# One-hot lookups in a DLRM tower: comparison numbers moved to PSUM, picks brought forward, one table split between two kinds of lookup

### What does this kernel compute?

```python
e = jnp.stack([tbl_0[ids[:, 0]], ..., tbl_26[ids[:, 26]]], axis=1)   # (2048, 27, 128)
dot = jnp.einsum('bnd,bmd->bnm', e, e)
z = dot.reshape(2048, 27 * 27)[:, idx]       # the 351 pairs i < j
h = jnp.concatenate([z, dense_ctx], axis=1)  # (2048, 367)
h = jnp.maximum(h @ W_top1 + b_top1, 0.0)    # 512
h = jnp.maximum(h @ W_top2 + b_top2, 0.0)    # 256
y = h @ W_top3                               # (2048, 1)
```

### Which lines change?

- The row numbers that VectorE compares the ids with are copied once by ScalarE from SBUF (`row_of`) to a bank of PSUM (`numbers`), and the comparisons read them there. The bank was `zturn`'s; the turned pairs now go through `layer`, the bank of the dense layers, with waits to match.
- The tenth table (1250 rows) is picked in units 1, 3, 5 and 7, and gathered by indirect DMA in units 0, 2, 4 and 6, which have 18 gathers in each tile.
- All nine tables of unit 0 are picked ahead of the loop over the tiles, and tile 0 is turned after the seventh of them. In the loop, tile n does the picks of the next unit instead of those half a unit ahead.
- The two halves of the dot products of a tile stand one step apart at other places of the step order; the picked rows are placed into `eT` in two copies; and the dense layers' pieces move by one step.

```diff
+
+LAST_IN = (1, 3, 5, 7)
 GATHERED = [f for f in range(FEATURES) if f not in PICKED]
 NP, NG = len(PICKED), len(GATHERED)
-ORDER = GATHERED + PICKED
+
...
+PICKS = [(u, k) for u in range(UNITS) for k in range(NP) if k < NP - 1 or u in LAST_IN]
 BUNCHES = 2
 BUNCH = max(CHUNKS) // BUNCHES
-PER_TILE = NP * BUNCHES // UNIT_TILES
-EARLY = NP // 2 * BUNCHES
-BEFORE_DOTS = 4
+BUNCHES_IN_ALL = BUNCHES * len(PICKS)
+FIRST_PICK = [sum(1 for v, _ in PICKS if v < u) for u in range(UNITS + 1)]
 RING = 3
 ID_SLOTS = 4
 RAW = 4
+TURN_EARLY = 6
+
+
+def bunches_in(n):
+
+    u = n // UNIT_TILES + 1
+    if u >= UNITS:
+        return (0,) * 5
+    both = BUNCHES * (FIRST_PICK[u + 1] - FIRST_PICK[u])
+    mine = both // 2 if n % UNIT_TILES else both - both // 2
+    return tuple((mine + 4 - j) // 5 for j in range(5))
+
...
-BANKFULS = [GATHERED[a:a + PER_BANK] for a in range(0, NG, PER_BANK)]
-NB = len(BANKFULS)
+NB = -(-(NG + 1) // PER_BANK)
+
+
+def gathered_in(n):
+
+    return GATHERED if n // UNIT_TILES in LAST_IN else GATHERED + PICKED[-1:]
+
+
+def bank_of(n, j):
+
+    return j * PER_BANK, min(PER_BANK, len(gathered_in(n)) - j * PER_BANK)
+
+
+def gathers_until(n, j):
+
+    return sum(bank_of(m, j)[1] for m in range(n % 2, n + 1, 2))
...
-        zturn = pb("zturn")
+
+        numbers = pb("numbers")
...
-            u, k, part = i // (NP * BUNCHES), i // BUNCHES % NP, i % BUNCHES
+            (u, k), part = PICKS[i // BUNCHES], i % BUNCHES
...
-        BUNCHES_IN_ALL = UNITS * NP * BUNCHES
+        def results_before(n):
+
+            if n == TILES - 1:
+                return MLP * (WHOLE + 1)
+            if n == TILES - 2:
+                return MLP * WHOLE
+            return max(0, MLP * ((n + 1) // 2 - 1) + (H1C if n % 2 == 0 else 0))
+
+        all_tables = tables | {PICKED[-1]: picked_tables[-1].rearrange("p (c d) -> (p c) d", d=DIM)}
...
-                for a, f in enumerate(GATHERED):
+                for a, f in enumerate(gathered_in(n)):
                     if n >= 2 and a % PER_BANK == 0:
                         pool.wait_ge(turned_filled, NB * (n - 2) + a // PER_BANK + 1)
                     pool.indirect_dma_start(
-                        rows[:, n % 2, a, :], None, tables[f],
+                        rows[:, n % 2, a, :], None, all_tables[f],
                         bass.IndirectOffsetOnAxis(ap=index[:, n, f:f + 1].bitcast(U32), axis=0),
...
-            def place_picked(n):
+            def place_picked(n, part):
                 u, t = n // UNIT_TILES, n % UNIT_TILES
-                if n >= 2:
+                if n >= 2 and part == 0:
                     act.wait_ge(dots_filled, 2 * (n - 1))
-                act.wait_ge(pick_copied, NP * (u + 1))
-                nc.scalar.copy(eT[:, n % 2, :, NG:FEATURES],
-                               pickedT[:, u % 2, :, t * TILE:(t + 1) * TILE].rearrange("p f b -> p b f"))\
+                if part == 0:
+                    act.wait_ge(pick_copied, FIRST_PICK[u + 1])
+                at, to = ((0 if u in LAST_IN else 1), NP // 2) if part == 0 else (NP // 2, NP)
+                nc.scalar.copy(eT[:, n % 2, :, NG + at:NG + to],
+                               pickedT[:, u % 2, at:to, t * TILE:(t + 1) * TILE].rearrange("p f b -> p b f"))\
                   .then_inc(picked_placed, 1)
...
                 nc.scalar.copy(zT[0:PAIRS, :, at:at + TILE],
-                               zturn[0:PAIRS, 0:PARTS * TILE].rearrange("p (a b) -> p a b", a=PARTS))\
+                               layer[0:PAIRS, 0:PARTS * TILE].rearrange("p (a b) -> p a b", a=PARTS))\
                   .then_inc(zT_copied, 1)
...
-            act.wait_ge(dots_cleared, 1)
-            nc.scalar.copy(ys[:, 0, 0:1], dots[0:1, 0, 0:1]).then_inc(table_in, 1)
-            for k in range(NP // 2):
-                split_high(k)
-                if k > 0:
-                    copy_picks(BUNCHES)
-            copy_picks(BUNCHES)
-            split_high(NP // 2)
-            split_high(NP // 2 + 1)
-
+            act.wait_ge(row_of_loaded, 16)
+            nc.scalar.copy(numbers[:, 0:ALL], row_of[:, :]).then_inc(numbers_ready, 1)
+            split_high(0)
+            split_high(1)
+            for k in range(FIRST_PICK[1]):
+                if k + 2 < NP:
+                    split_high(k + 2)
+                copy_picks(BUNCHES)
+                if k == TURN_EARLY:
+                    for j in range(NB):
+                        copy_turned(0, j)
+            act.wait_ge(weights_loaded, 16 * (PARTS + 4))
+            place_picked(0, 0)
+            place_picked(0, 1)
...
                     ids_of[:, at % ID_SLOTS, :].unsqueeze(1).to_broadcast([128, n, UNIT]),
-                    row_of[:, chunks.start:chunks.stop].unsqueeze(2).to_broadcast([128, n, UNIT]),
+                    numbers[:, chunks.start:chunks.stop].unsqueeze(2).to_broadcast([128, n, UNIT]),
                     ALU.is_equal).then_inc(onehot_ready, 1)
...
                 split_low(k)
-
-            at = NP * BUNCHES
+            used = BUNCHES * FIRST_PICK[1]
             for n in range(TILES):
-                upto = min(EARLY + PER_TILE * (n + 1) + BEFORE_DOTS + RING - 1, BUNCHES_IN_ALL)
-                while at < upto:
+
+                used += sum(bunches_in(n))
+                more = sum(bunches_in(n + 1)[0:2]) if n + 1 < TILES else 0
+                while at < min(used + more + RING - 1, BUNCHES_IN_ALL):
                     one_hots(at)
                     at += 1
                 regroup(n)
@@ -448,10 +479,10 @@
...
                 if n >= 1:
                     pe.wait_ge(zT_copied, n)
+                if results_before(n) > 0:
+                    pe.wait_ge(layer_copied, results_before(n))
                 for part in range(PARTS):
                     src = packed[:, part * ANCHORS:(part + 1) * ANCHORS, :].rearrange("p i k -> p (i k)")
-                    op = nc.tensor.transpose(zturn[0:PAIRS, part * TILE:(part + 1) * TILE], src, ident[:, :])
+                    op = nc.tensor.transpose(layer[0:PAIRS, part * TILE:(part + 1) * TILE], src, ident[:, :])
                 op.then_inc(zturn_filled, 1)
 
...
                         pe.wait_ge(layer_copied, result)
+                    if m == H1C and trip < WHOLE - 1:
+                        pe.wait_ge(zT_copied, t1 + 1)
                 else:
...
-            picks(EARLY)
             pe.wait_ge(ident_loaded, 16)
+            for k in range(FIRST_PICK[1]):
+                picks(BUNCHES)
+                if k == TURN_EARLY:
+                    for j in range(NB):
+                        turn_rows(0, j)
+            pe.wait_ge(weights_loaded, 16 * (PARTS + 4))
             for n in range(TILES - 1):
-                u = n // 2 - 1
-                turn_rows(n, 0)
-                picks(2)
-                if n % 2 == 1 and u >= 0:
-                    dense_layer(u, 1)
-                elif u >= 1:
-                    dense_layer(u - 1, 5)
-                turn_rows(n, 1)
-                if n >= 1:
-                    dot_products(n - 1, 0)
-                picks(2)
-                if n % 2 == 1 and u >= 0:
+                u, b = n // 2 - 1, bunches_in(n)
+                if n > 0:
+                    turn_rows(n, 0)
+                picks(b[0])
+                if u >= 0 and n % 2:
                     dense_layer(u, 2)
                 elif u >= 1:
                     dense_layer(u - 1, 6)
-                turn_rows(n, 2)
-                if n >= 1:
+                if n > 0:
+                    dot_products(n - 1, 0)
+                    turn_rows(n, 1)
+                picks(b[1])
+                if u >= 0 and n % 2:
+                    dense_layer(u, 3)
+                if n > 0:
                     dot_products(n - 1, 1)
-                picks(2)
-                if n % 2 == 1 and u >= 0:
-                    dense_layer(u, 3)
-                turn_rows(n, 3)
-                picks(2)
-                if n == 0:
-                    pe.wait_ge(weights_loaded, 16 * (PARTS + 4))
-                else:
+                    turn_rows(n, 2)
+                picks(b[2])
+                if n > 0:
+                    turn_rows(n, 3)
+                picks(b[3])
+                if n > 0:
                     turn_pairs(n - 1)
-                if n % 2 == 1 and u >= 0:
-                    dense_layer(u, 4)
-                turn_rows(n, 4)
-                picks(2)
-                if n % 2 == 0 and u >= 0:
-                    dense_layer(u, 0)
+                if u >= 0:
+                    dense_layer(u, 4 if n % 2 else 0)
+                if n > 0:
+                    turn_rows(n, 4)
+                picks(b[4])
+                if u >= 0:
+                    dense_layer(u, 5 if n % 2 else 1)
             n, u = TILES - 1, WHOLE - 1
+            dot_products(n - 1, 0)
             turn_rows(n, 0)
-            dense_layer(u, 1)
             dense_layer(u, 2)
-            dot_products(n - 1, 0)
+            dense_layer(u, 3)
```

(182 more changed lines are left out.)

6 lines of the change are left out of this document (2 added, 4 removed).

### What did one profiled run look like?

How to read it: one execution, slowest core, us unless ns; L and a number is a source line. 1 busy time by engine, 2 the same in 40 slices (tenths; PEclk the granted TensorE clock), 3 DMA queues, 4 the chain that set the end, 5 groups by cost and what they waited for, 6 DMA issues and landing times.

```text
span 440.0 us, 13589 instructions
## 1 busy us (share of the span) xinstructions
PE 364.3 (83%) x6156; PEld 324.5 (74%) x6156; DVE 232.7 (53%) x203; ACT 170.2 (39%) x283; POOL 319.2 (73%) x276
## 2 busy tenths in 40 slices
PE   1778679779889997979899797997899699987747
PEld 1767669768869897768788697886878489776636
DVE  4779939662739373662738365392838238431010
ACT  2334426251623552251523434262533316343422
POOL 5888878877878777787878787787878778776000
PEclk9998999998998998998989898999999889999997
DMA  6967432242423323232422313332333323222000
GB/s 153 323 209 230 101 81 78 64 98 52 87 74 72 74 60 94 61 91 52 83 69 74 77 49 91 77 78 64 75 83 69 78 57 87 51 50 51 0 3 2
DMA packets 25758, 36.53 MB, mean 83 GB/s; under 512 B 8651, under 2 KB 19668, under 8 KB 25701
## 3 DMA queue, kind: packets, MB, share of 16 engines
q0 software_dynamic: 8704, 17.84, 16.3%
q1 hardware_dynamic: 16708, 17.71, 16.0%
q10 hardware_dynamic: 288, 0.11, 0.1%
HBM read 35.63 MB, written 0.01 MB: 81 GB/s over the span
## 4 chain that ended last, share of the span: by engine, by line
POOL 55%; PE 21%; issue 17%; DMA 3%; ACT 2%; DVE 1%; DVEq 0%; ACTq 0%
POOL rows L182 55%; PE layer L530 5%; PE dots L491 4%; PE pick L475 4%; PE pick L476 3%; DMA rows<-in_tbl,index 3%; PE pick L530 2%; PE turned L455 2%; PE zturn L502 1%; DMA index<-in_ids 0%; ACT h L315 0%; ACT h L317 0%; ACT packed L300 0%; DVE onehot L414 0%; ACT eT L289 0%
## 5 line engine op out<-in xcount | busy, mean ns | idle before, releaser
L182 POOL DMA_INDIRECT rows<-in_tbl,index x272 | 319.0, 1173 | 85.0 <-issue 81.7
L414 DVE TENSOR_TENSOR onehot<-ids_of,row_of 128x1024 fp32r<-128x1024 int32 (+1 forms) x160 | 196.1, 1270 | 108.7 <-PE pick L476 103.1
L475 PE MATMUL pick<-onehot,hi 128*128 128x256 f32 x672 | 185.8, 310 | 26.0 <-DVE lo L423 11.3
L476 PE MATMUL pick<-onehot,lo 128*128 128x256 f32 x672 | 177.3, 297 | 2.4 <-issue 2.4
L475 PEld LDWEIGHTS pick<-onehot,hi 128*128 128x128 f32 x672 | 138.8, 206 | 30.7 <-DVE lo L423 11.6
L476 PEld LDWEIGHTS pick<-onehot,lo 128*128 128x128 f32 x672 | 139.1, 207 | 4.1 <-issue 4.1
L280 ACT COPY pickedT<-pick 128x256 f32<-128x256 f32 x80 | 29.9, 373 | 168.9 <-PE pick L476 168.8
L491 PE MATMUL dots<-eT 128*27 128x27 f32 x4096 | 55.1, 197 | 13.5 <-issue 9.8
L455 PE MATMUL turned<-ident,rows 128*128 128x128 f32 x272 | 45.9, 287 | 22.2 <-DMA rows<-in_tbl,index 22.0
L491 PEld LDWEIGHTS dots<-eT 128*27 128x27 f32 x4096 | 45.7, 108 | 24.5 <-issue 21.5
L431 DVE STREAM_TRANSPOSE pairs<-dots 128x864 f32<-128x864 f32 x16 | 17.3, 1083 | 82.8 <-PE dots L491 82.8
(11 more groups left out here) (26 smaller groups left out, 83.7 us busy)
## 6 DMA issues: line engine op xcount, KB each, us to landing
ids_of<-in_picked_ids SPq DMA_DIRECT2D x80, 128.0 KB
rows<-in_tbl,index POOLq DMA_INDIRECT x272, 3.4
pickedT<-in_picked SPq DMA_DIRECT2D x4, 512.0 KB, 6.4
eT<-in_picked SPq DMA_DIRECT2D x4, 512.0 KB, 6.4
pickedT<-in_picked SPq DMA_DIRECT2D x2, 640.0 KB, 4.0
w1s<-in_w SPq DMA_DIRECT2D x1, 768.0 KB
w2s<-in_w SPq DMA_DIRECT2D x1, 512.0 KB
index<-in_ids SPq DMA_DIRECT2D x1, 202.5 KB, 6.4
```

Of the source, the lines that this page charges most:

```text
L182: pool.indirect_dma_start(rows[:, n % 2, a, :], None, tables[f], bass.IndirectOffsetOnAxis(ap=index[:, n, f:f + 1].bitcast(U32), axis=0),) ...
L414: nc.vector.tensor_tensor(onehot[:, i % RING, 0:n, :], ids_of[:, at % ID_SLOTS, :].unsqueeze(1).to_broadcast([128, n, UNIT]), row_of[:, ch ...
L475: nc.tensor.matmul(bank[:, 0:UNIT], hi[:, part], onehot[:, i % RING, c, :], start=first, stop=False)
L476: op = nc.tensor.matmul(bank[:, 0:UNIT], lo[:, part], onehot[:, i % RING, c, :], start=False, stop=last)
```

### How fast was the old version?

| what | value |
|---|---|
| time, median of 3 runs | 443.31 us (440.65 to 448.42) |
| profiled execution: time / span | 441.79 us / 440.0 us |
| PE busy | 364.3 us (83%), 6156 matmuls |
| PE weight loads busy | 324.5 us (74%) |
| POOL (GpSimd) busy | 319.2 us (73%), 272 of 276 instructions are gathers |
| DVE busy | 232.7 us (53%) |
| ACT busy | 170.2 us (39%) |
| PE busy in 0 to 60 us / 400 to 440 us | 37.5 us / 26.3 us |
| first gather / end of the last steady stretch of gathers | 2.85 us / about 404 us |
| granted TensorE clock, mean | 0.953 |

### Faster or slower?

The edit saved 10.1% of the run time.

The changed kernel takes 398.3 us (median of 4 runs, 397.88 to 398.74) against 444.21 us (440.65 to 448.42, 4 runs) before: a ratio of 0.8991 with a 95% interval of 0.8933 to 0.9049. The profiled execution has a span of 396.9 us.

A forecast was written before the change was run, and what follows sets the result against it. GpSimd's gathers bounded the kernel before, TensorE would after: 355 us of work + 22 start + 14 tail + 15 between = 406 us, with 0 to 8 us more for the clock; predicted 409 us, 394 to 428.

The forecast's parts named there:

- GpSimd set the pace before, since its gathers are held while VectorE compares two operands in SBUF: GpSimd's gathers: 272 of 1173 ns, 0.30 us between, 400 us in all; the second SBUF operand holds GpSimd up.
- 280 gathers of 1.27 us, done near 365 us: Gathers with numbers in PSUM: 356 us plus a few us for low splits; GpSimd finishes near 365 us instead of 404.
- Then TensorE sets the end: TensorE, busy 364 us of 440 before and 46.39 of 50 us in the steady part, bounds the changed kernel.
- 9 us net: TensorE's picks of the tenth table in four units: 80 matmuls fewer, about -10 us; 8 more turns, about 1 us.
- TensorE idle for 22 us at the start, 14 at the tail and 15 between: Of TensorE's 76 us idle, table loads and tail stay; of 40 between, row waits mostly go, dots and handovers stay.
- 355 us of work, and up to 8 us more since the clock may fall as the gaps close: TensorE's work after fewer picks and more turns; granted clock, 0.93 in the busiest stretch, may fall, 0 to 8 us more.
- The shared bank costs a few us, and picks further ahead give them back: Bank shared by turned pairs and dense layers may cost a few us; picks further ahead give about as much back.
- a few us for these at the start: At the start, the table's low splits still read SBUF twice, adding a few us to GpSimd's 356 us of gathers.

### Why was the prediction right, and where it missed?

The forecast was 409 us (394 to 428); the kernel took 398.3 us against 443.3 before, so direction, mechanism and range held, and the middle was 11 us too high. The main cause of the gain is that GpSimd no longer waits for VectorE's comparisons. With only the row numbers moved to PSUM the kernel took 407.3 us against 441.1 us, which is 34 of the 45 us; the changed kernel with the numbers back in SBUF took 450.5 us. The rest goes with the split table: with all of the change but the split the kernel took 409.1 us.

- **GpSimd set the pace before, since its gathers are held while VectorE compares two operands in SBUF.** Right. Gathers took 1.96 us under comparisons with both operands in SBUF and take 0.94 to 0.95 us with one in PSUM; the mean went from 1173 to 950 ns. The Trainium skill, page "SBUF — State Buffer", section "Who interferes with whom", says that a VectorE instruction with two SBUF inputs contends with a GpSimd instruction that reads SBUF, and that one with at most one SBUF input does not, outside certain modes; the trace agrees, with 1.96 and 0.94 us. That it is the rate of GpSimd and not a gain of VectorE or TensorE was shown by leaving gathers out: with 160 instead of 272 of them, still held up by comparisons in SBUF, the kernel before took 403.5 us.
- **280 gathers of 1.27 us, done near 365 us.** A little long. They are 1.25 us apart in the loop, and the last one starts at 353.3 us, 50 us earlier than before (403.5 us).
- **Then TensorE sets the end.** Right. Its share of the chain went from 21% to 76%. Picking the tenth table in all units again made the time 409.1 us, 10.7 us more, where the forecast had 9 us net (80 matmuls at 0.12 us, less 1 us for 8 turns). While GpSimd sets the pace the same split seems to do harm: with the numbers in SBUF the changed kernel, order and split together, is 9.4 us slower than the kernel before, and its last gather starts 15.7 us later. The split by itself was not run there.
- **TensorE idle for 22 us at the start, 14 at the tail and 15 between.** Close. It is not busy for 53.7 us where the forecast had 51: 21.1 us up to 60 us, 20.1 us from there to 350 us, and 12.5 us behind. The middle part is 5 us more than the forecast; the wait that was new there is the one for the shared bank, below.
- **355 us of work, and up to 8 us more since the clock may fall as the gaps close.** This is the step that missed, in size and in sign. TensorE was busy for 343.2 us. I took 364 us of busy time as fixed work, though part of it was matmuls at half clock, and I read the clock of 0.93 in a busy stretch as a price of being busy. It was the price of the waits: behind an idle wait of 2.68 us for rows the granted clock stood at 0.50 until 202 us. With those waits gone the clock in the loop went from 0.95 to 0.99 while TensorE's busy share rose from 88% to 93%. The clock withheld over the span fell from 20.7 to 6.7 us (one minus the mean clock, times the span). These 14 us, which are the most that the clock can have given, and the 9 us less of picks are about the size of the 21 us by which busy time fell. The clean case is the kernel before with only the row numbers in PSUM: the same 6156 matmuls kept TensorE busy for 350.2 us instead of 364.3, with a clock of 1.00 from 60 to 350 us. There the clock withheld fell by 12 us, from 20.7 to 8.5; what the other 2 us are, the runs do not show.
- **The shared bank costs a few us, and picks further ahead give them back.** The cost is there, the return is not shown. TensorE waits 8.6 us in the changed kernel for ScalarE to copy the turned pairs out of the bank that they share with the dense layers, and 4.6 us in the old order with the numbers in PSUM; with a bank for each there is no such wait in these layers. With the new order and no split the kernel took 409.1 us, with the old order and the numbers in PSUM 407.3 us, and both share the bank. Neither the picks ahead nor the dots' halves apart show a gain of their own. Whether they help the split kernel was not tried.

### What carries over to other kernels?

If the gathers of GpSimd come at two durations, lay them beside VectorE's instructions in the timeline: here those that met a comparison with two SBUF operands took 1.96 us instead of 0.94, and one small operand copied once to PSUM gave back 34 us. Moving work from the engine that is busy to the one that sets the pace did not pay while that engine set the pace (9.4 us slower, together with the new order), and was worth 10.7 us once the pace had moved to TensorE; so free the pacing engine first. If the operand takes a PSUM bank that another use had, look for the wait that this brings (8.6 us here). When TensorE's waits are about to go, count its busy time at full clock, since part of what the profile calls busy is work slowed after those waits.

### What did the runs show of the hardware?

A held gather ends about 0.8 us behind the end of the VectorE instruction in progress. The timeline of the kernel before:

```profile
208.81 5.72 DVE L414 TENSOR_TENSOR onehot<-ids_of,row_of 128x1024 fp32r<-128x1024 int32 x5
208.88 1.93 POOL L182 DMA_INDIRECT rows<-in_tbl,index  x1 [0.30 <-issue]
...
215.65 0.95 POOL L182 DMA_INDIRECT rows<-in_tbl,index  x1 [0.30 <-issue]
```

One comparison takes 1.22 us, and in a row they begin 1.13 us apart. So the first ends near 210.03 us, and the gather that began at 208.88 us ends at 210.81 us, 0.78 us behind that. The next gather begins at 211.12 us, once the third comparison is under way, and is held in the same way, so each gather took two comparisons' time, 2.27 us from start to start, for as long as comparisons followed one another.

A hold needs the gather to begin under the VectorE instruction. In the changed kernel the ten subtractions of the table split still read SBUF twice, but beside five of them the gather begins just ahead or at most 0.03 us behind their start, and is not held:

```profile
18.21 1.22 DVE L451 TENSOR_TENSOR lo<-eT,hi 128x1024 fp32r<-128x1024 f32 x1
18.52 1.73 POOL L217 DMA_INDIRECT rows<-in_tbl,index  x1 [0.30 <-issue]
...
21.80 0.94 POOL L217 DMA_INDIRECT rows<-in_tbl,index  x1 [0.30 <-issue]
21.89 1.22 DVE L451 TENSOR_TENSOR lo<-eT,hi 128x1024 fp32r<-128x1024 f32 x1
...
33.01 1.28 DVE L451 TENSOR_TENSOR lo<-eT,hi 128x1024 fp32r<-128x1024 f32 x1
33.04 0.94 POOL L217 DMA_INDIRECT rows<-in_tbl,index  x1 [0.30 <-issue]
```

At 21.80 us the gather begins 0.09 us ahead, and neither instruction is slower. At 33.04 us it begins 0.03 us behind, and again takes 0.94 us, but the subtraction takes 1.28 us instead of 1.22. Five gathers began 0.3 to 1.2 us into a subtraction, at 9.48, 14.71, 18.52, 43.02 and 44.70 us; they took 1.01 to 1.73 us, and each ended 0.8 us behind the end of its subtraction. I had allowed a few us for these at the start; all holds together cost about 2 us (266.3 us of busy GpSimd against 280 x 0.944 = 264.3).
